# Basis mixes spread otherwise over the node tiles of a graph network's preparation, and its identifier round trip in two parts

## The edit

Two mixes move ahead of the edge-tile loop: one behind the prefix matmuls, one behind the first run matmuls (10 ahead becomes 12). `mixes_by` then gives 20 more inside that loop as before, three mixes per two tiles for tiles 20 to 33, and one mix per four tiles after that. By tile 33, 53 mixes are done where it were 40, and the last one stands at tile 77 where it was tile 70. On VectorE, seven tiles instead of three stand ahead of the wait for the broadcast identifiers. On GpSimd, the store of the identifiers and their broadcast load, which stood together at c = 42, are split: the store at c = 44, and the wait for it with the broadcast at c = 46. No operation is added or removed.

```diff
-MIX_D, MIX_PLACE = 5, 10
+MIX_D, MIX_S, MIX_PLACE, MIX_ORDER = 5, 10, 12, 14
...
             if c < ET // 2:
                 return MIX_PLACE + c + 1
-            return min(2 * CHUNKS, MIX_PLACE + ET // 2 + (2 * (c + 1 - ET // 2) + 2) // 3)
+            ordering = min(c + 1 - ET // 2, MIX_ORDER)
+            return min(2 * CHUNKS, MIX_PLACE + ET // 2 + 3 * ordering // 2 + (c + 1 - ET // 2 - ordering) // 4)
...
-            tiles(3)
+            tiles(7)
             dve.wait_ge(flags_loaded, 32)
...
             for k in range(MIX_PLACE):
                 keep_mix(k)
-                if k == MIX_PLACE - 2:
+                if k == MIX_S - 2:
...
-            def spread_ids():
+            def store_ids():
 
                 pool.wait_ge(dve_steps, mark["transposed"])
                 for d in "DS":
...
+            def spread_ids():
+
                 pool.wait_ge(stored, 4 * 16)
...
-                if c == tiles_at["transposed"] + 2:
+                if c == tiles_at["transposed"] + 4:
+                    store_ids()
+                if c == tiles_at["transposed"] + 6:
                     spread_ids()
...
-            for k in range(MIX_D, MIX_PLACE):
+            for k in range(MIX_D, MIX_S):
                 mix(k)
             pe.wait_ge(dve_steps, mark["prefix"])
...
+            mix(MIX_S)
             pe.wait_ge(dve_steps, mark["node tables"])
...
+            mix(MIX_S + 1)
             pe.wait_ge(dve_steps, mark["node columns"])
             for t in range(ET):
                 look_up(t)
```

## The computation

```python
# _L0: h = x @ W1; degree^-1/2 scaling; segment sums over the sorted edges
h = x @ W                                   # 10000x512 @ 512x256
deg = segment_sum(w, dst); dinv = where(deg > 0, rsqrt(deg), 0)
out = segment_sum(h[src] * norm[:, None], dst) + b
# _L1, twice: the relation weights are mixes of 30 bases of 512x512
w = einsum('rb,bio->rio', att, basis)
msgs[r] = (sigmoid(x_j @ gate_w[r]) * x_j) @ w[r]
agg = segment_sum(where(edge_type == 0, msgs[0], msgs[1]), row)
```

## Baseline

| | before |
|---|---|
| median of 3 runs | 3020.88 us (3019.12 to 3029.63) |
| profiled execution | 3023.25 us, span 3021.4 us |
| TensorE busy | 2257.6 us (75%) |
| VectorE busy | 1954.7 us (65%) |
| ScalarE busy | 1258.9 us (42%) |
| GpSimd busy | 1212.9 us (40%) |
| DMA | 549.52 MB, mean 182 GB/s |

### Its profile

One profiled execution on the slowest core, in us unless ns is written; L12 is line 12 of the kernel. 1 busy time (PEld: TensorE's weight loads), 2 busy tenths in 40 slices (PEclk: granted clock), 3 DMA queues, 4 the chain that ended last, 5 costly groups with the idle time before them and its releaser, 6 DMA issues. The chain is left out here.

```text
span 3021.4 us, 48701 instructions
## 1 busy us (share of the span) xinstructions
PE 2257.6 (75%) x11650; PEld 1785.9 (59%) x11650; DVE 1954.7 (65%) x4345; ACT 1258.9 (42%) x2360; POOL 1212.9 (40%) x1496
## 2 busy tenths in 40 slices
PE   5676576502799998979889979999709900399998
PEld 2355455301488886857668868888607700387886
DVE  7457231566577776868756644444598977666887
ACT  0222233523477776645545541111102255434776
POOL 3011222566555553767611122222000077534776
PEclk9797889555699998999989989999859955699999
DMA  7896786676566665877867762222004388655887
GB/s 218 203 246 168 233 240 179 205 230 200 162 204 203 201 200 183 149 142 146 147 219 245 246 213 84 84 89 88 28 0 147 132 259 255 196 167 190 276 269 230
DMA packets 278609, 549.52 MB, mean 182 GB/s; under 512 B 44092, under 2 KB 86720, under 8 KB 270200
## 3 DMA queue, kind: packets, MB, share of 16 engines
q1 hardware_dynamic: 210712, 398.05, 42.8%
q0 software_dynamic: 63152, 144.78, 19.9%
q10 hardware_dynamic: 4656, 5.64, 0.7%
HBM read 395.21 MB, written 193.50 MB: 195 GB/s over the span
## 5 line engine op out<-in xcount | busy, mean ns | idle before, releaser
L1227 PE MATMUL pM<-w_hi,xT_hi 128*128 128x512 f32 (+1 forms) x1766 | 737.8, 418 | 2.6 <-DVE xT_lo L1543 1.8
L1230 PE MATMUL pM<-w_hi,xT_lo 128*128 128x512 f32 (+1 forms) x1766 | 698.4, 395 | 0.0
L1229 PE MATMUL pM<-w_lo,xT_hi 128*128 128x512 f32 (+1 forms) x1766 | 694.5, 393 | 0.0
L1122 POOL DMA_INDIRECT rows<-rows_r,last_D x316 | 344.6, 1090 | 513.8 <-DMA rows_r<-rows 297.4
L1230 PEld LDWEIGHTS pM<-w_hi,xT_lo 128*128 128x128 f32 x1766 | 335.4, 190 | 77.4
L1227 PEld LDWEIGHTS pM<-w_hi,xT_hi 128*128 128x128 f32 x1766 | 336.9, 191 | 60.6 <-DVE xT_lo L1543 4.3
L1229 PEld LDWEIGHTS pM<-w_lo,xT_hi 128*128 128x128 f32 x1766 | 337.9, 191 | 57.5
L1215 PE MATMUL pT<-ident,rows 128*128 128x128 f32 x1112 | 164.9, 278 | 247.2 <-DMA rows<-rows_x,gather_D 199.2
L1190 POOL TENSOR_TENSOR rstd<-ve,half 128x1 f32<-128x1 f32 x316 | 204.9, 649 | 251.1 <-DVE ve L1635 247.0
L1215 PEld LDWEIGHTS pT<-ident,rows 128*128 128x128 f32 x1112 | 137.4, 143 | 280.7 <-issue 248.6
L1215 PE MATMUL pT<-ident,y 128*128 128x128 f32 x656 | 134.1, 325 | 212.0 <-ACT y L1424 207.7
(11 more groups left out here) (292 smaller groups left out, 4593.2 us busy)
## 6 DMA issues: line engine op xcount, KB each, us to landing
rows<-rows_x SPq DMA_DIRECT2D x316, 256.0 KB, 3.2
bases<-in_L_gnn_basis_dram SPq DMA_DIRECT2D x64, 960.0 KB, 9.4
rows_x<-rows SPq DMA_DIRECT2D x237, 256.0 KB
rows_r<-rows SPq DMA_DIRECT2D x80, 256.0 KB
low_bc<-in_x_dram POOLq DMA_DIRECT2D x79, 256.0 KB, 7.7
rows<-in_x_dram SPq DMA_DIRECT2D x79, 256.0 KB, 2.8
rows_a<-rows SPq DMA_DIRECT2D x79, 256.0 KB, 2.7
rows<-rows_a SPq DMA_DIRECT2D x79, 256.0 KB
```

The lines of the kernel that those rows point to most:

```text
L1122: pool.indirect_dma_start(out=tile[:, ring.slot(p, step), 0:width], out_offset=None, in_=source, in_offset=bass.IndirectOffsetOnAxis(ap=ta ...
L1227: nc.tensor.matmul(dst[:, 0:width], hi[:, at], high_w(k), start=begin and k == 0, stop=False, skip_group_check=not begin)
L1229: nc.tensor.matmul(dst[:, 0:width], hi[:, at], low_w(k), start=False, stop=False, skip_group_check=not begin)
L1230: last = nc.tensor.matmul(dst[:, 0:width], lo[:, at], high_w(k), start=False, stop=k == k_tiles - 1, skip_group_check=not begin)
```

## A guess before measuring

The prediction took the DMA engines to bound most of the preparation, and TensorE the late tiles once relieved of mixes. +2 + 30 - 52 + 13 - 3 = -10 us gave 3010 us, between 2994 and 3027.

## Measured

The edit hardly moved the run time (+0.26%).

Over 9 runs each, the changed kernel takes 3031.18 us (3026.37 to 3040.01) and the kernel before 3023.45 us (3018.5 to 3029.63). The ratio is 1.0026, 95% interval 1.0014 to 1.0037: some 8 us slower (4 to 11 us by the interval). The profiled execution took 3032.18 us, its span is 3030.4 us.

A forecast was written before the change was run, and what follows sets the result against it.

The forecast's parts named there:

- +2 for the loop's start: Ahead of the edge-tile loop: the two mixes placed there hold the loop back some 2 us.
- +30 in tiles 20 to 34: Tiles 20 to 33, 21 mixes instead of 10: at 7.5 us a tile VectorE's ordering work waits; about 30 us longer.
- -42 in the late tiles: From tile 34 on: 52 us of DMA saved, 13 us of it lost to TensorE, 3 us saved by the identifier trip.
- TensorE as their limit: From tile 34 on: with quarter mixes TensorE binds at 2.9 us a tile against 2.6 us of DMA; about 13 us lost.
- a granted clock of 0.9: Late tiles with quarter mixes: TensorE's assumed share of full speed, giving an estimated 2.9 us a tile.
- idle time at the ordering matmuls: Tiles 20 to 33: the DMA still idles at the ordering matmuls, since only two buffers of bases can fill; no separate size.
- VectorE's ordering work at 4 to 5 us a tile: Tiles 20 to 33: VectorE's ordering work had 4 to 5 us a tile and would wait for TensorE at 7.5 us.
- what the late tiles give back: From tile 34 on: 13 fewer mixes, 4.0 us of DMA each, save 52 us, of which about 13 are lost.
- -3 for the identifier trip: GpSimd's queue: the split saves its wait for the store, some 3 us; the broadcast still stands ahead of x.
- The two mixes ahead: Ahead of the loop: two mixes on bases already loaded win about 6 us of DMA time, but delay the loop some 2 us.
- The way to the other side: Late tiles: granted clock falls to about 0.75, 3.5 us a tile; with the longer stage, near 3028 us; slower given 0.08.

## Review

### Why the prediction of a small gain was wrong

The forecast was 3010 us, 10 us faster: +2 for the loop's start, +30 in tiles 20 to 34, -42 in the late tiles. The traces show +1.1, +38.2 and -28.7 us, +10.6 in sum.

**Main cause.** The change made the kernel slower, ratio 1.0026 (1.0014 to 1.0037), because it puts 21 mixes between tiles 20 and 34, more than VectorE's ordering work there can hide, and the tiles that lose these mixes give back less than that costs. With the old spread put back alone, the ratio is 0.9996 (0.9985 to 1.0007): the spread costs 9 us. The stage grew from 92.4 to 130.1 us and the tiles after it shrank from 201.6 to 172.3 us. With only one mix per tile the stage took 95.5 us and the kernel had a ratio of 0.9985 (0.9972 to 0.9997). So the first 4 mixes moved cost 0.8 us each and the next 7 cost 4.9 us each, while all return only 2.6 to 2.7 us each. That the DMA binds the overfull stage is shown by halving the bytes of each mix: 130.1 fell to 102.8 us. Some 10 us over the 92.4 us remain then, and were not split further.

**Where it was right.** It held that tiles 20 to 34 would be bound by the DMA and stall VectorE, and that the late tiles, relieved of mixes, would not be bound by the DMA; halving the bytes shows both. It named TensorE as their limit. What the traces show is a chain through TensorE and ScalarE, which the stores' issues lengthen. Tiles 60 to 77 of the changed kernel take 48.9 us, 2.9 each, as estimated, but in part by luck: the estimate took a granted clock of 0.9, the clock from 475 us on was 1.00, and tiles with a store of 5 us, which it had not priced, made up for it.

**The stage, mis-sized.** It was put at +30 us; it measured +38.2 (91.9 to 130.1). At 7.5 us for each of 14 tiles the DMA works 105 us, and +30 leaves some 17 us for its idle time at the ordering matmuls. Measured were 109 us busy (0.84 of 130.1) and 21 us idle: it moved 230 to 237 GB/s in its full windows, not 250, and only 110 at 300 to 325 us. The prediction also put VectorE's ordering work at 4 to 5 us a tile, from one window; without the one tile of 24 us at the ordering matmuls, the 13 others took 5.2 us each in the kernel before. That is near the 5.6 us of DMA that one mix and one tile ask for, and fits the low price of the first 4 mixes moved.

**The step that failed: what the late tiles give back.** The prediction took the DMA, 95% busy at 400 to 492 us, for the limit of the late tiles and so priced each of 13 mixes taken out at its 4.0 us of DMA time, -52 us, of which TensorE's limit would take 13; with -3 for the identifier trip that gave -42. Measured is -28.7 (201.0 to 172.3), 2.2 us a mix. The DMA's busy time did fall by 53 us (share times length, 165 to 112), but its idle time grew by 24, from 36 to 60 us. In the kernel before, at 350 to 530 us, TensorE's queue had hardly waited for a DMA, apart from the 22.4 us of one wait behind the broadcast:

```profile
PEld ps_xT L546 <- DMA low_bc<-in_x_dram: 30.4, 9, 22.4
...
PEld ps_mix L537 <- DMA bases<-in_L_gnn_basis_dram: 0.5, 1, 0.5
```

So a busy DMA was not a binding one: SyncE's loads of bases themselves waited for a mix on TensorE to free a buffer, 85.6 of those 92 us. What a mix costs there is what it adds to the chain. From tile 48 on the median tile takes 2.4 us without a mix, 4.1 with one, and 5.4 with one whose store is issued (in the changed kernel, at a lower DMA share, 2.4, 3.8 and 5.2). By these lengths two mixes add 4.7 us, 2.35 each, and 13 of them an estimated 31 us, near the 28.7 measured. The first 4 mixes moved returned 2.7 us each as well, and halving the bytes of the mixes left shortened the late tiles of the changed kernel by only 4.5 us. That the chain was the limit already before the change is read from that trace; no run with half the bytes or without the issues was made of the kernel before.

**ScalarE's part in that chain.** In the changed kernel four DMA issues of 1.4 us in all stand ahead of the scaling of h and the split of the next x. With these issues moved to SyncE a storing tile took 3.3 instead of 5.05 us, the stretch 165.6 us, and the kernel came to 1.0009 (0.9998 to 1.002). VectorE's two comparisons of over 5 us each, which come behind the broadcast, are no part of the loss: their two tiles take 6.2 and 6.5 us in both kernels.

**The trip.** Its 3 us don't show: alone, the trip in two parts gave a ratio of 1.0006 (0.9995 to 1.0017). GpSimd's wait for the store fell from 7.5 to 1.1 us, but TensorE's wait for x stayed at 22 us, behind the broadcast.

**The two mixes ahead.** They were put at +2 us at the loop's start, with the DMA time won behind it. Tile 0 came 0.7 us later in the changed kernel and 1.5 us later with these two mixes alone, and alone they gave 0.9994 (0.9984 to 1.0003), no gain clear of the noise.

**The way to the other side.** The prediction's slower case, near 3028 us, let the late tiles lose by a granted clock of 0.75. The end was slower, but not by that: the mean granted clock of the late tiles is 0.87, and 0.86 before. It fell in tiles 20 to 34 (0.80 to 0.72), where TensorE stood for bases 27.6 us.

### What to carry to other kernels

A transfer moved under another engine's work is nearly free only up to the rate that this work hides (here one mix of 4.0 us per tile of VectorE work), and past that it costs more than its own time; find that rate first and fill to it, not over it. The other side of the sum needs its own price. A DMA share of 0.95 does not say that anybody waits for it: before you price an item taken out by its DMA time, look up who waits for a DMA in that stretch, and if nobody does, price it by what it adds to the chain of engines. Where that is a chain of short operations, look for DMA issues standing in the program of an engine on it.

### What the runs showed of the hardware

Four DMA issues of 32 KB each hold ScalarE for 1.3 to 1.4 us, more than twice its copy of 128x512 (0.60 us); on SyncE they take as long (1.31 us) but stand in no tile's chain. With bases, x and h in flight together the DMA moved 238 to 253 GB/s in windows with a share of 0.95 to 0.97. In the windows of the broadcast it moved 302 GB/s at 0.97 (350 to 375 us of the kernel before) and 310 at 0.92 (400 to 425 us of the changed one).
